# Graph layers on one core: four-head softmax on half-length streams, and target flags made ahead of the source sort

**Trace summary.** The page is one execution under the profiler, slowest core; times in us unless marked ns, Lnnn a source line. Parts: engine busy times, 40 slices in busy tenths (PEclk is TensorE's granted clock), DMA queues, the critical chain, the costliest instruction groups (busy, mean ns, idle before and its releaser), DMA issues. The chain is left out here.

```text
span 10511.3 us, 140712 instructions
## 1 busy us (share of the span) xinstructions
PE 5291.3 (50%) x26198; PEld 4316.5 (41%) x26199; DVE 7289.6 (69%) x16274; ACT 3355.5 (32%) x6963; POOL 5882.6 (56%) x5976
## 2 busy tenths in 40 slices
PE   0101355555558886565645453463444365444455
PEld 0101154545336665453234442353444264444354
DVE  9999566666456666884136667886666687666688
ACT  5422155555312222562101111461111174111165
POOL 0047677777647775440047773354777354777544
PEclk9755566666557766787755655685555587555578
DMA  0011222222326664332765552242333243333233
GB/s 12 0 31 49 53 50 51 51 51 51 43 84 179 179 179 129 96 115 72 234 195 154 153 154 69 75 131 69 104 104 104 54 134 101 104 104 104 75 103 111
DMA packets 958784, 1027.52 MB, mean 98 GB/s; under 512 B 118102, under 2 KB 715903, under 8 KB 958707
## 3 DMA queue, kind: packets, MB, share of 16 engines
q1 hardware_dynamic: 740819, 586.17, 18.6%
q0 software_dynamic: 187936, 413.32, 16.0%
q10 hardware_dynamic: 29952, 27.28, 0.8%
HBM read 666.25 MB, written 360.04 MB: 98 GB/s over the span
## 5 line engine op out<-in xcount | busy, mean ns | idle before, releaser
L999 PE MATMUL psum<-sb_qt,sb_fw 128*128 x6688 | 1704.4, 431 | 1731.4 <-DVE sb_xt L889 1711.7
L999 PEld LDWEIGHTS psum<-sb_qt,sb_fw 128*128 128x128 f32 x6688 | 1453.6, 308 | 1965.8 <-issue 1965.8
L894 POOL DMA_INDIRECT sb_xt<-scr_tab_xl,sb_xt x1664 | 1589.9, 955 | 675.8 <-issue 504.7
L1048 ACT ACTIVATE sb_fw<-psum 128x512 f32<-128x512 bf16 x840 | 501.4, 597 | 3724.1 <-PE psum L993 3712.5
L1308 PE MATMUL psum<-sb_xt,sb_fw 128*128 128x132 f32 (+2 forms) x6656 | 1134.2, 329 | 550.8 <-DVE sb_xt L1244 366.1
L1308 PEld LDWEIGHTS psum<-sb_xt,sb_fw 128*128 128x128 f32 x6656 | 997.0, 228 | 688.8 <-ACT sb_fw L1336 416.9
L894 POOL DMA_INDIRECT sb_xt<-scr_tab_msg,sb_xt x832 | 810.1, 974 | 481.9 <-issue 237.9
L894 POOL DMA_INDIRECT sb_xt<-scr_tab_kv,sb_xt x832 | 813.9, 978 | 350.0 <-issue 216.1
L894 POOL DMA_INDIRECT sb_xt<-scr_tab_dst,sb_xt x880 | 843.8, 959 | 281.4 <-issue 265.1
L885 POOL TENSOR_TENSOR sb_fw<-sb_iota,sb_dlm 128x512 f32<-128x512 bf16 x416 | 473.8, 1141 | 772.1 <-POOLq L136 408.6
L885 POOL TENSOR_TENSOR sb_fw<-sb_iota,sb_dl 128x512 f32<-128x512 bf16 x416 | 468.1, 1127 | 621.3 <-PE psum L1308 346.0
(11 more groups left out here) (388 smaller groups left out, 11658.6 us busy)
## 6 DMA issues: line engine op xcount, KB each, us to landing
sb_xt<-scr_spill SPq DMA_DIRECT2D x832, 256.0 KB, 2.9
scr_spill<-sb_xt SPq DMA_DIRECT2D x624, 256.0 KB, 2.3
scr_spill<-sb_tt SPq DMA_DIRECT2D x208, 256.0 KB, 2.3
scr_tab_msg<-sb_fw SPq DMA_DIRECT2D x50, 1024.0 KB, 5.3
scr_tab_msg<-sb_fw SPq DMA_DIRECT2D x25, 2048.0 KB, 16.3
scr_attr<-sb_la SPq DMA_DIRECT2D x208, 128.0 KB, 1.8
sb_xt<-scr_attr ACTq DMA_DIRECT2D x208, 128.0 KB
sb_xt<-scr_tab_xl,sb_xt POOLq DMA_INDIRECT x1664
```

Of the source, the lines that this page charges most:

```text
L894: pool.indirect_dma_start(out=ring[:, j, :], out_offset=None, in_=table, in_offset=bass.IndirectOffsetOnAxis(ap=idx[:, j:j + 1], axis=0))\
L999: m = pe.matmul(qps(b)[:, j, 0:qw], OHT[:, b, j, :], qt[:, bass.ds(tiles[j], 1), :].rearrange("p a q -> p (a q)"), start=True, stop=True)
L1048: act.activation(OHT[:, b, :, :], turned(b), ACT.Copy).then_inc(s_ohc.sem, 1)
```

**Starting point.**

| | before |
|---|---|
| median of 3 runs | 10525.32 us (10505.39 to 10526.12) |
| the profiled execution | 10513.11 us, span 10511.3 us |
| VectorE (DVE) busy | 7289.6 us, 69% of the span |
| GpSimd (POOL) busy | 5882.6 us, 56% |
| TensorE (PE) busy, mean granted clock | 5291.3 us, 50%; 0.646 |
| ScalarE (ACT) busy | 3355.5 us, 32% |

**Computes.**

```python
# layer 0: weighted sums over the edges that leave a node, no maximum
edge_e = jnp.exp(powers)
e_rowsum = jax.ops.segment_sum(edge_e, src, num_segments=N)
...
# layer 1, eight heads; uses edge_attr (100,000 x 64)
e = (edge_attr @ We).reshape(-1, H, C)
logits = jnp.sum(q[dst] * (k[src] + e), axis=-1) / np.sqrt(C)
m = jax.ops.segment_max(logits, dst, num_segments=n)
ex = jnp.exp(logits - m[dst])
denom = jax.ops.segment_sum(ex, dst, num_segments=n)
agg = jax.ops.segment_sum((ex / denom[dst])[..., None] * (v[src] + e), dst, num_segments=n)
...
# layer 2, four rules; segments are (edge type, target)
seg = edge_type * n_nodes + dst
m = jax.ops.segment_max(scores, seg, num_segments=nseg)
ex = jnp.exp(scores - m[seg])
attn = ex / jax.ops.segment_sum(ex, seg, num_segments=nseg)[seg]
attn_mean = attn.mean(axis=-1)
...
# layer 3, twice, four heads
e = jnp.einsum('ehc,hc->eh', jax.nn.leaky_relu(msg, SLOPE), att)
m = jax.ops.segment_max(e, dst, num_segments=n_nodes)
ex = jnp.exp(e - m[dst])
denom = jax.ops.segment_sum(ex, dst, num_segments=n_nodes)
out = jax.ops.segment_sum((ex / (denom[dst] + 1e-16))[:, :, None] * xl[src], dst, num_segments=n_nodes)
```

**Modification.** The softmaxes of layer 2 and of both GATv2 passes run on 3,328 values to a partition: their logits now lie four to an edge without gaps, and a turn packs four values of group g beside four of group g + 26, so each of 26 turned tiles has 128 columns where it had 256. They use flags of their own (cK4, cD4), and only four short scans instead of eight carry values from row to row. Layer 1 keeps the full length and cD.

The making of the flags moves: it stands in six stages between the making of the source records and the source sort, and those stages also carry attribute gathers and their stores. Comparing and counting equal neighbours is one instruction there. What is left at the old place copies two index lists and waits for the last attribute stores.

Of the gathers that layer 0's loop carried, those of groups 40 to 51 go to the other stages: its first 40 turns have four more gathers than the rest, instead of its first 52, and the stages from the flags on carry 168 steps instead of 156. The source sort itself still has 108.

```diff
+HOSTED = 40
+ATTR_STEPS = (C // U - 1) * G + G - HOSTED
...
+        cD4 = sb("cD4", [P, SEQ // 2 + 1], U8)
+        cK4 = sb("cK4", [P, SEQ // 2 + 1], U8)
         LA = sb("la", [P, G, C, HD])
...
         LAF = LA[:, :, :, :].rearrange("p g c h -> p (g c h)")
+        LA4 = over(LAF, 0, [G, C, HD // 2])
...
+        def attr_step(s):
+
+            return (s // (T - 1), s % (T - 1)) if s < (T - 1) * G else (HOSTED + s - (T - 1) * G, T - 1)
...
+        def turn(tag, src, dst, wide, attrs=(0, 0), stores=(0, 0)):
...
+            turns, W = G // 4, (2 if wide else 1) * P
...
-                            dve.tensor_copy(PLACE[:, h, :], src[:, bass.ds((i * 4 + 2 * h) * P, 2 * P)])\
-                                .then_inc(s_here[h].sem, 1)
+                            src(lambda to, of: dve.tensor_copy(to, of), PLACE[:, h, 0:W], i * 2 + h).then_inc(s_here[h].sem, 1)
...
-                            for j in range(2):
+                            for j in range(W // P):
...
+                @block.gpsimd
+                def _(pool):
+                    fetch_attrs(pool, attrs)
+
+                @block.sync
+                def _(sp):
+                    store_attrs(sp, stores)
...
+        def halves(t, i):
+
+            return t.rearrange("p (b g) c h -> p b g c h", b=2)[:, :, bass.ds(i, 1), :, :].rearrange("p b g c h -> p (b g) c h")
+
+        in_place = lambda place: place.rearrange("p (c b h) -> p b c h", b=2, h=HD // 2)
+        from_halves = lambda copy, place, i: copy(in_place(place), halves(LA4, i))
+        to_halves = lambda copy, place, i: copy(halves(LA4, i), in_place(place))
...
+        REP = over(XT, 0, [SEQ])
+        KEYI = over(KEPT, 0, [C, G, 4], I32)[:, :, :, 0]
+
+        def repeated_keys(tag, attrs, stores):
 
...
+            keyi = over(FW, 0, [G, C], I32)
+            with sem.block() as block:
+                @block.vector
+                def _(dve):
+                    s_v.link(dve, dve.tensor_scalar(keyi, KEYI.rearrange("p c g -> p g c"), 6, None, ALU.logical_shift_right))
+                    s_v.inc(dve.tensor_copy(REP.rearrange("p (g c h) -> p g c h", c=C, h=HD), bc(keyi, 3, HD)))
...
+        def repeated_kinds(tag, attrs, stores):
...
+                    for b in range(2):
+                        s_v.inc(dve.tensor_copy(kinds[:, b], bc(KEYI[:, :, b * G // 2:(b + 1) * G // 2].rearrange("p c g -> p g c"), 3, H)))
+                    s_v.inc(dve.memset(dl[:, G * C:], NEG))
+                    s_v.inc(dve.memset(dlm[:, G * C:], NEG))
+                    key = KEYI.rearrange("p c g -> p g c")
+                    s_v.link(dve, dve.tensor_scalar(keyi, key, 63, None, ALU.bitwise_and))
+                    s_v.link(dve, dve.tensor_copy(gc(typ), keyi))
+                    s_v.link(dve, dve.tensor_scalar(keyi, key, 6, P - 1, ALU.logical_shift_right, ALU.bitwise_and))
+                    s_v.inc(dve.tensor_copy(tmp, keyi))
+                    s_v.link(dve, dve.tensor_scalar(keyf, key, float(NIL * 64), NEG, ALU.is_ge, ALU.mult))
+                    s_v.link(dve, dve.tensor_tensor(gc(dl), tmp, keyf, ALU.add))
+                    s_v.link(dve, dve.tensor_scalar(tmp, gc(typ), float(TYPES), NEG, ALU.is_equal, ALU.mult))
+                    s_v.inc(dve.tensor_tensor(gc(dlm), gc(dl), tmp, ALU.add))
+
+                @block.gpsimd
+                def _(pool):
...
+        def flags(tag, kinds, attrs, stores):
...
+            n = SEQ // 2 if kinds else SEQ
+            up, down = (up4, down4) if kinds else (up8, down8)
+            keys_of = over(FW, 0, [n])
+            nodes = over(XT, 0, [n], I32)
...
+                    def compare(flag, whole, of, edge):
+                        s_v.inc(dve.scalar_tensor_tensor(flag[:, 1:n], of[:, 1:n], 1.0, of[:, 0:n - 1], ALU.mult, ALU.is_equal,
+                                                         accum_out=whole[:, 2:3]))
+                        s_v.inc(dve.tensor_tensor(flag[:, 0:1], of[:, 0:1], edge[:, 0:1], ALU.is_equal))
+                        s_v.link(dve, dve.tensor_tensor(flag[:, n:n + 1], of[:, n - 1:n], edge[:, 1:2], ALU.is_equal))
+                        s_v.inc(dve.tensor_tensor(whole[:, 0:1], whole[:, 2:3], flag[:, 0:1], ALU.add))
+                        s_v.link(dve, dve.tensor_tensor(whole[:, 1:2], whole[:, 2:3], flag[:, n:n + 1], ALU.add))
+                        s_v.link(dve, dve.tensor_scalar(whole[:, 0:2], whole[:, 0:2], float(n), None, ALU.is_equal))
+
                     dve.wait_ge(s_pe.sem, 1)
-                    s_v.inc(dve.tensor_tensor(flag[:, 0:1], LAF[:, 0:1], PS[:, 2, 0:1], ALU.is_equal))
-                    s_v.inc(dve.tensor_tensor(flag[:, SEQ:SEQ + 1], LAF[:, SEQ - 1:SEQ], PS[:, 2, 1:2], ALU.is_equal))
-                    s_v.wait(dve)
-                    s_v.inc(dve.tensor_reduce(whole[:, 0:1], flag[:, 0:SEQ], AX.X, ALU.min))
-                    s_v.inc(dve.tensor_reduce(whole[:, 1:2], flag[:, 1:SEQ + 1], AX.X, ALU.min))
-
-
+                    compare(*((cK4, whole_k) if kinds else (cD, whole_d)), keys_of, PS[:, 2, :])
+                    if kinds:
+                        edge = over(XT, n, [2], I32)
+                        s_v.inc(dve.tensor_copy(nodes, keys_of))
+                        s_v.link(dve, dve.tensor_copy(edge, PS[:, 2, 0:2]))
+                        s_v.inc(dve.tensor_scalar(nodes, nodes, 6, None, ALU.logical_shift_right))
+                        s_v.link(dve, dve.tensor_scalar(edge, edge, 6, None, ALU.logical_shift_right))
+                        as_float, edge_float = over(FW, 0, [n]), over(FW, n, [2])
+                        s_v.inc(dve.tensor_copy(as_float, nodes))
+                        s_v.link(dve, dve.tensor_copy(edge_float, edge))
+                        compare(cD4, whole_d4, as_float, edge_float)
...
+        def lists(stores):
+
+            sem = Phase()
+            s_v = sem("li_v")
+            gc = lambda t: t[:, 0:G * C].rearrange("p (g c) -> p g c", c=C)
+            with sem.block() as block:
+                @block.vector
+                def _(dve):
+                    for index, w in ((src_i, 1), (prj_i, 3)):
+                        s_v.inc(dve.tensor_copy(gc(index), LIST.rearrange("p c g w -> p w g c")[:, w]))
+
+                @block.sync
+                def _(sp):
+                    store_attrs(sp, stores)
+                    attr_kept_all(sp)
...
-        def softmax(tag, flag, whole, divide, scale=1.0):
+        def softmax(tag, flag, whole, H, divide, scale=1.0):
...
+            n = SEQ * H // HD
+            XS, FS, TS, LS = (over(buf, 0, [n]) for buf in (XT, FW, TT, LAF))
...
-                        for h in range(HD):
-                            f, x = heads[h](rowf, 0), PS[0:1, 0, 0:P].rearrange("p (c h) -> p h c", h=HD)[:, h, :]
+                        for h in range(H):
+                            f, x = heads[h](rowf, 0), PS[0:1, 0, 0:P].rearrange("p (c h) -> p h c", h=H)[:, h, :]
                             if kind == "back":
-                                v.inc(dve.tensor_tensor_scan(back(heads[h](row, 0)), back(f), back(x), 0.0, ALU.mult, ALU.add))
+                                v.inc(dve.tensor_tensor_scan(back(heads[h](row, HD - H)), back(f), back(x), 0.0, ALU.mult, ALU.add))
                             elif kind == "max":
...
+                    v.link(dve, dve.tensor_scalar(TS, flag[:, 0:n], BIG, -BIG, ALU.mult, ALU.add))
+                    v.link(dve, dve.tensor_tensor_scan(FS, TS, XS, -BIG, ALU.add, ALU.max))
+                    carried(FS[:, n - 1:n], "max")
+                    v.link(dve, dve.tensor_tensor_scan(FS, TS, XS, carry[:, 2:3], ALU.add, ALU.max))
                     last_value_back()
-                    v.link(dve, dve.tensor_tensor(XT[:, :], XT[:, :], TT[:, :], ALU.subtract))
+                    v.link(dve, dve.tensor_tensor(XS, XS, TS, ALU.subtract))
                     at.shifted = v.n
                     if divide:
                         dve.wait_ge(s_a.sem, 1)
-                        sums = lambda init: dve.tensor_tensor_scan(FW[:, :], flag[:, 0:SEQ], XT[:, :], init, ALU.mult, ALU.add)
+                        sums = lambda init: dve.tensor_tensor_scan(FS, flag[:, 0:n], XS, init, ALU.mult, ALU.add)
                         v.link(dve, sums(0.0))
-                        carried(FW[:, SEQ - 1:SEQ], "sum")
+                        carried(FS[:, n - 1:n], "sum")
                         v.link(dve, sums(carry[:, 2:3]))
                         last_value_back()
-                        v.link(dve, dve.reciprocal(TT[:, :], TT[:, :]))
-                        v.link(dve, dve.tensor_tensor(XT[:, :], XT[:, :], TT[:, :], ALU.mult))
+                        v.link(dve, dve.reciprocal(TS, TS))
+                        v.link(dve, dve.tensor_tensor(XS, XS, TS, ALU.mult))
...
-                    with pool.Fori(0, G) as i:
+                    with pool.Fori(0, HOSTED) as i:
...
-                    with pool.Fori(G, EG) as i:
+                    with pool.Fori(HOSTED, EG) as i:
...
```

(149 more changed lines are left out.)

22 lines of the change are left out of this document (10 added, 12 removed).

**Estimate beforehand.** VectorE's back-to-back scans were taken to bound the softmaxes, GpSimd's gathers (one per 1.25 us) layer 0's loop. 96 + 80 + 3 + 24 + 62 - 8 = 257 us off gave 10,268 us, 8 in 10 between 10,215 and 10,330.

**Effect.** Faster: a run takes 2.5% less time than it did.

The changed kernel takes 10,259.1 us (median of 4 runs, 10,253.7 to 10,261.0); the kernel before took 10,525.7 us beside it. The ratio is 0.9749, with a 95% interval of 0.9733 to 0.9766: 267 us or 2.5% faster.

The account below looks back on a forecast made before the run.

Parts of the forecast that it names:

- The four parts forecast: Softmaxes with carries (96 + 80 + 3), turns (24), layer 0's loop (62) and flag stages (-8): 257 us off.
- Softmaxes: Softmaxes of layer 2 and both GATv2 passes: half of some 192 us, 96 us, goes; two GATv2 halves save 80 us.
- the shorter carries: Carrying values from row to row in the softmaxes: shorter carries add 3 us to the saving.
- Turns: Six turns around the softmaxes: at half the width an estimated 4 us less each, 24 us.
- Layer 0's loop: Loop loses 12 sets of four attribute gathers; VectorE's wait of 5.4 us per such turn gives 62 us.
- The flag stages: Old key and flag stages, about 118 us, go; about 18 us stays, six new stages cost 108 us: +8 us.
- The strongest way to a slower kernel: Full attribute ring delays sort steps (+194), new stages' gathers take twice as long (+80), loop unchanged (+62): 10,600 us; slower 0.02.
- the ring: Source sort: attribute ring full at its start, each of 108 steps waits a further 1.8 us for a store, +194 us.

**Why the prediction held, and which of its steps were off.**

**The cause.** Most of the gain is made by the length of the rows that VectorE scans in the softmaxes of layer 2 and of the two GATv2 passes. Halving them took 175 us off the softmax stages and 27 us off the turns around them (a turn transposes the logits, so that VectorE can scan along a row, or back again). In layer 2's softmax VectorE was busy for 193 of 208.7 us before and for 100 of 113.1 after. With full-length rows alone put back the kernel took 10,481 us, 0.9970 of the kernel before instead of 0.9749: 233 of the 267 us were gone. Of the 220 us by which the spans of the two profiled executions differ, 202 are in these softmaxes and turns; among the other stages layer 1's aggregation grew most, by 25 us.

**Luck in the total.** The time forecast, 10,268 us, is 9 us from the 10,259 measured, closer than its parts. The four parts forecast came to 238 us in the profiled executions and not to the 257 of the sum; layer 1's aggregation, which the forecast did not have, gave 20.

**Softmaxes: 179 us forecast (with the shorter carries), 175.0 measured.** The forecast halved the scans and the other passes over the row. This held: a scan of 6,656 values took 14.09 us and one of 3,328 took 7.15, the reciprocal 41.75 and 20.95. That is 2.1 ns an element for a scan, against 1.07 for an elementwise product of two rows (7.09 us for 6,656). The Trainium skill, "DVE: opcode table, instruction layouts, handler registers and perf-mode slots", Datapath and trigger behaviour, says that the built-in scan program runs at half throughput; these rows agree.

**Turns: 24 us forecast, 26.7 measured.** The forecast took 4 us less for each of the six as an estimate. A turn went from 19.4 to 14.9 us and not to a half: VectorE's copy of 128 columns took 0.23 us where one of 256 took 0.29, and the waits for TensorE between the copies shrank by little.

**Layer 0's loop: 62 us forecast, 53.0 measured.** The change took 12 of 52 sets of four attribute gathers out of the loop. The mechanism held: GpSimd issues one gather per 1.26 us and VectorE waits for the rows. With all 52 sets put back into the loop alone, it took 1453.8 us instead of 1398.2, and layer 1's projection, which then has 12 sets fewer, stayed at 111.3. The size was a little high. The forecast shared VectorE's wait of 279 us out over 52 turns of the loop as 5.4 us each (12 of them are 64, where the sum has 62), but some 21 us of that wait stood in the loop's last three turns, which had no attribute gathers; the other 52 waited 5.0 us each. The turns without attribute gathers now take 21.1 us, by the starts of their steps, where the others take 26.2; 12 x 5.1 is 61, and the other 8 us are in the 40 turns that kept theirs (about 0.1 us longer each), the first turn (1.0 us longer) and the loop's ends.

**The flag stages: 8 us dearer forecast, 16.5 measured.** The flags say where a value has the same key as its neighbour; the change makes them in six new stages, which also carry 64 attribute gathers. The step that failed is the price of these stages, 108 us forecast and 122.4 measured (what stayed at the old place took 12.2 instead of 18). The forecast took 1.25 us for every gather; beside VectorE's long instructions some took much longer. GpSimd and VectorE in the stage that compares the target keys (start, duration):

```profile
656.27 0.95 POOL L599 DMA_INDIRECT sb_la<-in_edge_attr,sb_kept  x1 [3.92 <-ACTq L136]
657.52 6.98 POOL L599 DMA_INDIRECT sb_la<-in_edge_attr,sb_kept  x1 [0.30 <-issue]
664.81 0.95 POOL L599 DMA_INDIRECT sb_la<-in_edge_attr,sb_kept  x1 [0.30 <-issue]
```

```profile
656.59 7.09 DVE L796 SCALAR_TENSOR_TENSOR sb_cD<-sb_fw 128x6655 uint8<-128x6655 f32 x1 [3.30 <-PE psum L791]
...
664.12 0.37 DVE L802 TENSOR_SCALAR sb_whole_d<-sb_whole_d 128x2 f32<-128x2 f32 x1
```

A gather that began 0.9 us into the long compare ended at 664.50 us, 0.82 us behind the compare's end, and took 6.98 us instead of 0.95. In the last flag stage four more were long, beside two compares and three passes between them:

```profile
704.46 0.95 POOL L599 DMA_INDIRECT sb_la<-in_edge_attr,sb_kept  x1 [5.07 <-ACTq L136]
705.72 3.52 POOL L599 DMA_INDIRECT sb_la<-in_edge_attr,sb_kept  x1 [0.30 <-issue]
709.55 3.73 POOL L599 DMA_INDIRECT sb_la<-in_edge_attr,sb_kept  x1 [0.30 <-issue]
713.58 2.42 POOL L599 DMA_INDIRECT sb_la<-in_edge_attr,sb_kept  x1 [0.30 <-issue]
716.30 3.43 POOL L599 DMA_INDIRECT sb_la<-in_edge_attr,sb_kept  x1 [0.30 <-issue]
720.03 0.95 POOL L599 DMA_INDIRECT sb_la<-in_edge_attr,sb_kept  x1 [0.30 <-issue]
```

```profile
704.79 3.62 DVE L796 SCALAR_TENSOR_TENSOR sb_cK<-sb_fw 128x3327 uint8<-128x3327 f32 x1 [2.95 <-PE psum L791]
...
709.27 1.90 DVE L808 CAST sb_xt<-sb_fw 128x3328 int32<-128x3328 f32 x1
...
711.26 1.89 DVE L810 TENSOR_SCALAR sb_xt<-sb_xt 128x3328 int32<-128x3328 int32 x1
...
713.28 1.89 DVE L813 CAST sb_fw<-sb_xt 128x3328 f32<-128x3328 int32 x1
...
715.28 3.62 DVE L796 SCALAR_TENSOR_TENSOR sb_cD<-sb_fw 128x3327 uint8<-128x3327 f32 x1
```

So 20 gathers made that stage 37.7 us long. Of the five long gathers four ended 0.82 to 0.83 us behind the end of the long pass in which they began; the one begun at 709.55 outlasted two passes. The compares paid nothing: with no gathers beside them they took 7.09 and 3.62 us as well. The five long gathers of these two stages cost 15.3 us over 0.95 each, about what the forecast lacked (14.4); all 64 gathers together cost 20.0 us over it. The Trainium skill, "GPSIMD Engine Reference", Specifications, says that GpSimd's way to the on-chip memory is shared with VectorE, with contention from VectorE instructions that are in a 2-port perf mode or have two inputs there. The compares read two such inputs, and the three long gathers beside them agree; the two others began beside casts, which read one, and no row shows in which mode these ran. No run took the long VectorE instructions away from the gathers and left all else.

**What the moved flags bring.** Without any gather the six stages took 75.1 us, with the 12.2 left at the old place 87 against 118 before. Of these 31 us, 18 are in the two stages that compare, 22.0 us each before and 9.6 and 16.4 now: behind each compare stood two passes of 7.08 us that found whether all flags of a row are set, and the compare now counts along. The old stages also carried 16 gathers, and the second turn has half the columns now; no run separates these. The 64 gathers that the new stages carry cost 47 us there; put into the source sort, which GpSimd ends, they lengthened it by 79 us. The place itself is worth nothing that shows: with the six stages moved back behind layer 1's projection, carrying as many gathers, the kernel took 0.9739 of the kernel before against 0.9749, and the two intervals overlap. What pays is that stages in which GpSimd has time to spare take gathers out of layer 0's loop, in both places that were tried.

**What the forecast did not have.** Layer 1's aggregation, which adds up that layer's messages per node and has as many instructions on every engine as before, became 20 us shorter and the first GATv2 aggregation 10 us longer (441.7 to 421.3 and 421.4 to 431.6), nearly the same in every kernel with half-length streams; with full-length ones both go back to about their old times. Shifting the big buffers by 32 bytes in either kernel moved neither, so that offset isn't the cause; what is stays open.

**The strongest way to a slower kernel** that the forecast named was a source sort held up by a full ring of attribute stores, gathers twice as long and no gain in layer 0's loop. The sort took 585.4 us against 583.5, so the ring held nothing up; longer gathers came, but for 20 us, not 80; and the loop gained its 53 us.

**What to carry to other kernels.**

Where one engine runs long instructions alone, back to back, price a shorter row by the time of an element and take the stage's whole saving to the end: for the three softmaxes this was within 3%. A moved load is worth what the stage it leaves waits for, less what the stage it joins must wait; look for stages in which the issuing engine idles, and don't expect anything from the place as such. When gathers are put beside long VectorE instructions, look up in a trace what a gather takes there and don't use its time alone.

**What the runs showed that was not expected.**

A stage can shift by 20 us though its own instructions are as many as before. The aggregation of layer 1 took 441.7, 446.3 and 443.8 us in the three kernels with full-length streams and 419.6 to 421.3 in the five with half-length ones. Its groups, from a window inside the stage, with full-length streams and in the changed kernel (idle time before them at the end):

```profile
L1388 PEld LDWEIGHTS psum<-sb_xt,sb_fw 128*128 128x128 f32 x1616 | 249.8, 230 | 164.4 <-ACT sb_fw L1416 95.3 <-issue 67.8
...
L1324 DVE TENSOR_TENSOR sb_xt<-sb_xt,sb_la 128x512 f32<-128x512 f32 x202 | 178.1, 882 | 22.0 <-issue 22.0
```

```profile
L1403 PEld LDWEIGHTS psum<-sb_xt,sb_fw 128*128 128x128 f32 x1641 | 242.4, 222 | 150.5 <-ACT sb_fw L1431 105.7 <-issue 44.7
...
L1339 DVE TENSOR_TENSOR sb_xt<-sb_xt,sb_la 128x512 f32<-128x512 f32 x204 | 173.9, 852 | 11.3 <-issue 11.3
```

The idle time that nothing in the profile explains ("issue") is 22.0 against 11.3 us before VectorE's products and 67.8 against 44.7 before TensorE's weight loads. VectorE's products are slower too, 882 against 852 ns. The granted TensorE clock, a mean over stretches at 1.2 and at 2.4 GHz, was 0.84 of full speed in this stage in the three kernels with full-length streams and 0.86 or 0.87 with half-length ones, and no run tells whether this is cause or effect; in the first GATv2 aggregation it was 0.86 in either, though that stage differs by 10 us. The kernels also differ in the number and place of the instructions ahead of the stage. An offset of 32 bytes of the buffers is excluded by the two shifted runs, and the cause stays open.
